# GNN kernel, layer 0: VectorE evicts two of each step's 21 tiles of counts, ScalarE the other 19

### Which function is being tuned?

```python
msgs = x[edge_src]
summed = jax.ops.segment_sum(msgs, edge_dst, num_segments=n)
cnt = jax.ops.segment_sum(jnp.ones_like(edge_dst, dtype=x.dtype), edge_dst, num_segments=n)
neigh_mean = summed / jnp.maximum(cnt, 1.0)[:, None]
h = jnp.concatenate([x, neigh_mean], axis=1)
return jax.nn.relu(h @ W + b)
...
```

### What was edited?

VectorE copies the counts of tiles 6 and 14 of each step, each one directly after it has written the one-hots of tile 9 or 17. TensorE's wait before a count product goes to the semaphore of the engine that evicts the tile three before. The table of low parts gets a buffer of its own, and the mask of the last gathered chunk may now end inside a row of it; with this kernel's sizes it is the same region as before.

```diff
@@ -30,9 +30,15 @@
 CHUNK0 = P * C0
 E0 = ND * T * P
 I0 = -(-(E - E0) // CHUNK0)
-MASKED0 = (E0 + I0 * CHUNK0 - E) // C0
-assert E0 + I0 * CHUNK0 - E == MASKED0 * C0 and I0 >= ND + 2 and I0 <= P
+TWICE0 = E0 + I0 * CHUNK0 - E
+MASKED0 = [(TWICE0 // C0, TWICE0 % C0, C0)] + [(TWICE0 // C0 + 1, 0, TWICE0 % C0)] * (TWICE0 % C0 > 0)
+assert I0 >= ND + 2 and I0 <= P
 RING = 3
+BY_DVE = (6, 14)
+DVE_UPTO = [sum(t <= k for t in BY_DVE) for k in range(T)]
+ACT_UPTO = [k + 1 - DVE_UPTO[k] for k in range(T)]
+N_DVE, N_ACT = len(BY_DVE), T - len(BY_DVE)
+assert max(BY_DVE) + RING < T
 assert T % RING == 0
 D = 6
 LO, HI = 125, 100
...
@@ -377,6 +384,12 @@
 
             first = (j // NQ) * QN + j % NQ
             return slice(first, first + NQ * (NP - 1) + 1, NQ)
+
+        def counts_of(slot, k):
+            return counts[0:LO, slot, 0:HI * TD].rearrange("p (b h e) -> p b h e", b=2, e=TD)[:, :, :, k * D:k * D + D]
+
+        def counted_in(k):
+            return ps[0:LO, PS_COUNT[k % RING]:PS_COUNT[k % RING] + 2, 0:KEYS // 2].rearrange("p b (h d) -> p b h d", d=D)
 
         @block.sync
         def _(sp):
...
@@ -559,7 +572,7 @@
             act.wait_ge(rest, 1)
             nc.scalar.activation(h3[0:NP, :, F:2 * F], h_sb[0:NP], ACT.Copy).then_inc(split, 1)
 
-            act.sem_inc(evacuated, RING)
+            act.sem_inc(evacuated, N_ACT)
             act.sem_inc(act2_done, 1)
             act.sem_inc(scaled, 2 * NG)
             act.sem_inc(copied, 1)
...
@@ -578,16 +591,14 @@
                 if k == 0:
                     act.wait_ge(dense, m + 1)
                 act.wait_ge(counted, m * T + k + 1 + RING)
-                nc.scalar.activation(
-                    counts[0:LO, slot, 0:HI * TD].rearrange("p (b h e) -> p b h e", b=2, e=TD)[:, :, :, k * D:k * D + D],
-                    ps[0:LO, PS_COUNT[k % RING]:PS_COUNT[k % RING] + 2, 0:KEYS // 2].rearrange("p b (h d) -> p b h d", d=D),
-                    ACT.Copy).then_inc(evacuated, 1)
+                nc.scalar.activation(counts_of(slot, k), counted_in(k), ACT.Copy).then_inc(evacuated, 1)
 
             def dense_step(r, n, s, slot, use, then):
                 m = r * ND + s
                 if in_range(s, 0, ND):
                     for k in range(T):
-                        evacuate(m, slot, k)
+                        if k not in BY_DVE:
+                            evacuate(m, slot, k)
             walk(act, passes0, dense_step, lambda r: act.wait_ge(L0.opened, r + 1), count=I0, tail=TAIL0)
 
             norm_help(1)
...
@@ -661,6 +672,7 @@
             dve.sem_inc(L0.added, 1)
             dve.sem_inc(dense_added, 2)
             dve.sem_inc(dense_out, 1)
+            dve.sem_inc(dve_evacuated, N_DVE)
             dve.sem_inc(L1.added, 1)
             dve.sem_inc(feats, 2 * NG)
             dve.sem_inc(prod_b, 2 * NG)
...
@@ -841,9 +853,10 @@
                 start = base[:, s:s + 1] if isinstance(s, int) else base[:, bass.ds(s, 1)]
                 nc.vector.tensor_tensor(local[:, 0:tiles], edges, start.broadcast_to([P, tiles]), ALU.subtract).then_inc(L.based, 1)
                 dve.wait_ge(L.based, n + 1)
+                for upto, first, after in masked:
+                    nc.vector.memset(local[0:upto, first:after], -1.0).then_inc(L.masked, 1)
                 if masked:
-                    nc.vector.memset(local[0:masked, 0:tiles], -1.0).then_inc(L.masked, 1)
-                    dve.wait_ge(L.masked, r + 1)
+                    dve.wait_ge(L.masked, (r + 1) * len(masked))
                 nc.vector.tensor_tensor(out, columns, local[:, 0:tiles].unsqueeze(2).broadcast_to([P, tiles, W]),
                                         ALU.is_equal).then_inc(L.onehot, 1)
 
...
@@ -906,6 +919,11 @@
                 nc.vector.tensor_scalar(hot_lo[:, k % RING], iota16[:, 0:P], lo_now[:, slot, k:k + 1], None, ALU.is_equal)
                 nc.vector.tensor_scalar(hot_key[:, k % RING], iota16, code_now[:, slot, k:k + 1], None, ALU.is_equal).then_inc(hot, 1)
 
+            def evacuate(m, slot, k):
+                dve.wait_ge(counted, m * T + k + 1 + RING)
+                dve.wait_ge(dense, m + 1)
+                nc.vector.tensor_copy(counts_of(slot, k), counted_in(k)).then_inc(dve_evacuated, 1)
+
             def add_rows(n, s, m_added):
                 at = window(s)
                 dve.wait_ge(L0.scattered, n + 3)
...
@@ -937,6 +955,8 @@
                 for k in range(T):
                     if full:
                         hot_of(m, slot, k)
+                        if k - RING in BY_DVE:
+                            evacuate(m, slot, k - RING)
                     if k == 0 and in_range(s, 2, ND + 2) and not is_early(s):
                         take_dense(s - 2, m - 2)
                     if k == 1 and not is_first(s):
...
@@ -946,7 +966,7 @@
                     if k == T // 2:
                         dve.wait_ge(L0.dst_in[slot], use * 16 + 16)
                         dve.wait_ge(L0.scattered, n + 2)
-                        one_hot(L0, r, n, s, onehot0, dst_sb[:, slot, 0:C0], MASKED0 if last else 0)
+                        one_hot(L0, r, n, s, onehot0, dst_sb[:, slot, 0:C0], MASKED0 if last else [])
                 if last:
                     add_rows(n, s, (r + 1) * ND + 2)
             walk(dve, passes0, dense_step, at_end=end_layer0, count=I0, tail=TAIL0)
...
@@ -1148,7 +1168,11 @@
 
             def count(m, k):
                 pe.wait_ge(hot, m * T + k + 1)
-                pe.wait_ge(evacuated, m * T + k + 1)
+                before, round_ = (k - RING, 1) if k >= RING else (T - RING + k, 0)
+                if before in BY_DVE:
+                    pe.wait_ge(dve_evacuated, (m + round_) * N_DVE + DVE_UPTO[before])
+                else:
+                    pe.wait_ge(evacuated, (m + round_) * N_ACT + ACT_UPTO[before])
                 for b in range(2):
                     ins = nc.tensor.matmul(ps[:, PS_COUNT[k % RING] + b, 0:KEYS // 2], hot_lo[:, k % RING],
                                            hot_key[:, k % RING, b * (KEYS // 2):(b + 1) * (KEYS // 2)], start=True, stop=True)
...
@@ -1156,7 +1180,8 @@
 
             def times_h(c, slot, k):
                 if k == 1:
-                    pe.wait_ge(evacuated, c * T + T + RING)
+                    pe.wait_ge(evacuated, c * N_ACT + 2 * N_ACT)
+                    pe.wait_ge(dve_evacuated, c * N_DVE + 2 * N_DVE)
                     pe.wait_ge(dense_out, c + 1)
                 for j in range(PIECES[k].start, PIECES[k].stop):
                     ins = nc.tensor.matmul(ps[:, PS_DENSE, 0:NH3], counts[0:LO, slot, j * TD:j * TD + WIDE],
```

More of the change, by code:

```diff
@@ L231, in gnn @@
         code_tab = h_flat[:, 0:TILES]
-        lo_tab = h_flat[:, TILES:TILES + (TILES + 1) // 2].bitcast(f16)
+        lo_tab = sb("lo_tab", [P, TILES], f16)
         dense_sb = sb("dense_sb", [P, NH3])
@@ L330, in gnn @@
         coded, split, rest, h3_ready = sem("coded"), sem("split"), sem("rest"), sem("h3_ready")
-        picked, hot, counted, evacuated = sem("picked"), sem("hot"), sem("counted"), sem("evacuated")
+        picked, hot, counted = sem("picked"), sem("hot"), sem("counted")
+        evacuated, dve_evacuated = sem("evacuated"), sem("dve_evacuated")
         dense, dense_out, spotted, placed, dense_added = (sem(t) for t in ("dense", "dense_out", "spotted", "placed", "dense_added"))
@@ L1007, in products @@
                 dve.wait_ge(L1.scattered, n * NG + NG)
-                one_hot(L1, r, n, s, onehot[:, slot], dst_sb[:, slot], MASKED if is_last(s) else 0)
+                one_hot(L1, r, n, s, onehot[:, slot], dst_sb[:, slot], [(MASKED, 0, C)] if is_last(s) else [])
                 def vectors_by_sh1(g):
```

### What did one profiled run look like?

The page is one execution under the profiler, slowest core; times in us unless marked ns, Lnnn a source line. Parts: engine busy times, 40 slices in busy tenths (PEclk is TensorE's granted clock), DMA queues, the critical chain, the costliest instruction groups (busy, mean ns, idle before and its releaser), DMA issues.

```text
span 5904.1 us, 135401 instructions
## 1 busy us (share of the span) xinstructions
PE 4808.0 (81%) x38742; PEld 3058.2 (52%) x38742; DVE 4287.2 (73%) x10857; ACT 3407.0 (58%) x10769; POOL 4337.9 (73%) x4403
## 2 busy tenths in 40 slices
PE   0888888888858888888888888888888888888887
PEld 0676676677654444444444444444444444444444
DVE  4888888888836777777767777777777777777776
ACT  0788888888815555555555555555555555555554
POOL 1777777777747777777777777777777777777775
PEclk9999999999959999998989988998998999899998
DMA  3000000000011111111111111111111111111111
GB/s 69 12 13 13 13 13 13 13 13 13 13 20 19 18 19 19 18 19 19 18 19 19 19 19 19 19 18 19 19 18 19 19 18 19 19 19 18 19 19 24
DMA packets 525313, 109.97 MB, mean 19 GB/s; under 512 B 450464, under 2 KB 521369, under 8 KB 525150
## 3 DMA queue, kind: packets, MB, share of 16 engines
q0 software_dynamic: 140288, 71.94, 8.3%
q1 hardware_dynamic: 384348, 37.45, 5.1%
q10 hardware_dynamic: 642, 0.17, 0.0%
HBM read 104.35 MB, written 4.81 MB: 18 GB/s over the span
## 4 chain that ended last, share of the span: by engine, by line
POOL 50%; issue 21%; PE 14%; DMA 5%; ACT 3%; DVE 3%; POOLq 1%; DVEq 0%; SPq 0%; ACTq 0%
POOL rows L514 50%; PE ps L1263 6%; DMA rows<-h_dram,src_sb 4%; PE ps L1249 2%; ACT shared L631 1%; PE ps L1224 1%; DVE both L1034 1%; DMA src_sb<-in_src 1%; PE ps L1232 1%; ACT shared L629 1%; PE ps L1204 1%; PE ps L1244 1%; PE ps L1272 1%; PE ps L1279 1%; POOLq L141 0%
## 5 line engine op out<-in xcount | busy, mean ns | idle before, releaser
L514 POOL DMA_INDIRECT rows<-h_dram,src_sb x4372 | 4307.8, 985 | 1470.3 <-issue 1448.4
L1263 PE MATMUL ps<-both,onehot 128*56 128x256 f32 x6456 | 1756.6, 420 | 0.0
L1027 DVE TENSOR_TENSOR both<-ps,shared 128x768 f32<-128x768 f32 x807 | 771.7, 956 | 849.1 <-PE ps L1249 788.7
L581 ACT ACTIVATE both<-ps 125x600 bf16<-125x600 f32 x2079 | 1228.8, 695 | 239.0 <-PE ps L1153 235.7
L1263 PEld LDWEIGHTS ps<-both,onehot 128*56 128x56 f32 x6456 | 842.1, 141 | 737.1 <-issue 299.9
L627 ACT ACTIVATE shared<-rows 128x32 f32<-128x32 f32 x807 | 187.2, 232 | 1655.3 <-DMA rows<-h_dram,src_sb 1650.9
L631 ACT ACTIVATE shared<-rows,sh_sb 128x24 f32<-128x24 f32 x3228 | 1006.1, 312 | 0.0
L1153 PE MATMUL ps<-shared,act 128*128 128x300 bf16 x4158 | 877.6, 296 | 108.4 <-DVE shared L907 86.8
L629 ACT ACTIVATE shared<-rows,sh_sb 128x8 f32<-128x8 f32 x3228 | 921.1, 285 | 0.0
L1249 PE MATMUL ps<-w_sb,act 64*128 64x256 f32 x6456 | 831.9, 377 | 0.0
L907 DVE TENSOR_SCALAR shared<-both,code_now 128x600 bf16<-128x600 f16 x2079 | 822.5, 396 | 0.0
(11 more groups left out here) (157 smaller groups left out, 3567.0 us busy)
## 6 DMA issues: line engine op xcount, KB each, us to landing
rows<-h_dram,src_sb POOLq DMA_INDIRECT x4372, 2.4
rad_sb<-in_edge_attr SPq DMA_DIRECT2D x538, 24.0 KB
sh_sb<-in_edge_attr SPq DMA_DIRECT2D x269, 24.0 KB
src_sb<-in_src SPq DMA_DIRECT2D x269, 6.0 KB
dst_sb<-in_dst SPq DMA_DIRECT2D x269, 6.0 KB
h_dram<-h_sb SPq DMA_DIRECT2D x8, 390.6 KB
src_sb<-in_src SPq DMA_DIRECT2D x104, 5.5 KB
dst_sb<-in_dst SPq DMA_DIRECT2D x104, 5.5 KB
```

The lines of the kernel that those rows point to most:

```text
L514: pool.indirect_dma_start(out=rows[:, slot, c, 0:F], out_offset=None, in_=h_dram[k], in_offset=bass.IndirectOffsetOnAxis(ap=src_sb[:, slot ...
L581: nc.scalar.activation(counts[0:LO, slot, 0:HI * TD].rearrange("p (b h e) -> p b h e", b=2, e=TD)[:, :, :, k * D:k * D + D], ps[0:LO, PS_C ...
L1027: nc.vector.tensor_tensor(prod[slot][:, ts, 4 * B:7 * B].rearrange("p t (g w u) -> p t g w u", g=3, w=MUL), weights_of(slot, g)[:, :, 0:3 ...
L1263: ins = nc.tensor.matmul(ps[0:W, PS_SUM, 0:4 * B], onehot[:, slot, c], features, start=(c == 0), stop=(c == C - 1))
```

### How fast was the old version?

| what | value |
| --- | --- |
| measured, median of 3 | 5911.37 us (5910.34 to 5920.21) |
| profiled execution, its own time | 5905.9 us |
| its span | 5904.1 us |
| busy share of the span | PE 81%, PEld 52%, DVE 73%, ACT 58%, POOL 73% |
| ACT L581, evictions of counts | 2079, 1228.8 us busy |
| DVE L907 and L906, one-hots | 2079 each, mean 396 and 289 ns |
| PE L1153, count products | 4158, mean 296 ns |

### Faster or slower?

New time over old: 1.0138, so slower.

| what | before | after |
| --- | --- | --- |
| median of 3 | 5911.37 us | 5992.87 us (5988.28 to 6005.69) |
| ratio | | 1.0138, 95% interval 1.0109 to 1.0167 |
| profiled execution, its own time | 5905.9 us | 5992.87 us |
| its span | 5904.1 us | 5991.1 us |
| first to last one-hot of the dense steps | 1456.6 us | 1534.7 us |

A forecast was written before the change was run, and what follows sets the result against it. GpSimd's 11 gathers were taken to bound each of layer 0's 99 dense steps at 14.87 us; the copies' delay about used up TensorE's 1.2 us wait, summing to zero, so 5914 us was expected, between 5900 and 5938 us.

The forecast's parts named there:

- The gathers set the pace of the kernel before: Layer 0 dense steps: GpSimd's 11 gathers, 1.35 us each, fill 14.87 us a step, and TensorE waits for their rows.
- Two evictions fewer are worth nothing on ScalarE: ScalarE in dense steps: losing two of 21 evictions, 0.59 us each, only lengthens its 2.4 us wait for TensorE.
- A copy takes VectorE 0.75 us: VectorE in dense steps: 600 elements out of PSUM estimated at about 0.75 us, two copies at 1.5 us a step.
- TensorE's 1.2 us wait for rows is the room for a delay: TensorE in dense steps: the copies' delay about uses up its 1.2 us wait, summing to zero while GpSimd stays slowest.
- The 1.5 us is partly absorbed, for VectorE is ahead late in a step: Late in a dense step: a tile handed over there should be partly absorbed, though much of the 1.5 us delays TensorE.
- VectorE has the idle time for the copies, 13.7 us busy in a step of 14.87: VectorE in dense steps: busy 12.2 us, idle 2.7 us; with the copies 13.7 us, still under 14.87.
- The way to a slower kernel: Dense steps: delay passes TensorE's 1.2 us slack by 0.3 us over 99 steps, 5941 us; slower by over 0.2%, chance 0.35.
- The other slow way: GpSimd in dense steps: VectorE's extra work slows the gathers, 1.047 us each against 985 ns over the whole kernel.
- A faster kernel would need shorter gathers, and nothing shortens them: GpSimd's gathers: only shorter ones could speed the kernel, and nothing here shortens them; faster by over 0.2%, chance 0.12.
- handing over: Rival in the experiments: passing tiles between two evicting engines, ScalarE and VectorE, costs time; no chance given.
- TensorE's split wait: Part of the handing-over rival: TensorE waiting on two engines' evictions costs time; no chance given.
- The moved table: Rival: giving the table of low parts its own buffer, which moves buffers behind it, costs; about 5930 us, no chance given.

### Why was the prediction wrong?

The main cause: VectorE's two copies of 770 ns stand where TensorE waits for VectorE's next one-hots, or for the copy itself. They lengthen the dense chain (one-hots, count products, evictions) by 1.30 us a step, and only 0.51 us of that was hidden behind GpSimd's gathers. The other 0.79 us, over 99 steps, is the 78 us by which the dense steps grew. Three numbers show it: with 8 of the 11 gathers a step the chain of the kernel before took 14.20 us a step where the whole took 14.71; with the copies it takes 15.50; and with the same copies put behind the one-hots of tiles 19 and 20 it took 14.38 in the fastest of ten executions, and the kernel ran 0.26% faster than before by the medians.

Of the 78 us some 11 came back behind the dense steps, where fewer gathers were left to wait for, so layer 0 grew by 67 us. The two profiled executions differ by 87 us, the medians by 81. The other 20 us of the 87 stand in layer 1, which the change does not touch; why stays open.

Point by point:

- The gathers set the pace of the kernel before: right. Taking three of eleven away made it 1.2% faster.
- Two evictions fewer are worth nothing on ScalarE: right. Its wait for TensorE only grew, from 2.4 to 3.6 us a step.
- A copy takes VectorE 0.75 us: right, 0.770 us.
- TensorE's 1.2 us wait for rows is the room for a delay: this is the step that failed. With 8 gathers instead of 11 the kernel before showed a room of 0.51 us a step (0.58 once the gathers had fallen behind). While TensorE waited for rows, VectorE was held too: it waited 0.8 us a step for TensorE to sum them, and so got no further ahead. With fewer gathers TensorE's wait for one-hots rose from 1.3 to 2.2 us a step. A wait that goes away hands part of its time to the next one.
- The 1.5 us is partly absorbed, for VectorE is ahead late in a step: hardly, and this is the second step that failed. 1.30 of 1.54 us came through, and the copy of tile 14 alone added 0.65 us to the bare chain.
- VectorE has the idle time for the copies, 13.7 us busy in a step of 14.87: the sum was near, 13.3 us measured, and proved nothing. Of its idle time 1.3 us a step is one wait, for the dense result behind the last tile. Copies behind tiles 9 and 17 leave that wait as it was, 1.3 us before and after. Copies just before it fill it, and it fell to nothing.
- The way to a slower kernel was seen, passing the slack, but sized at 0.3 us a step with 5941 us. It was 0.79 us, and 5993.
- The other slow way, gathers slowed by VectorE, did not happen: their mean length went from 1.046 to 1.012 us.
- A faster kernel would need shorter gathers, and nothing shortens them: wrong in its second half. With the copies at the end of the step the gathers took 1.010 us, and 11 of them with their gaps of 0.306 us fill 14.5 us instead of 14.87. That let its fastest execution go below the old pace; the gathers of a typical one have no trace.

The rivals: handing over and TensorE's split wait are not the main cause, since operations of the same length that hand nothing over cost 60 of the 81 us, and real copies at the end of the step cost nothing. The moved table alone measured 0.9998. The split wait does seem to have a small price. Where TensorE waits for the one-hots of tile 11, its count product starts 57 to 58 ns (median) after the one-hot has ended in each of the four kernels in which ScalarE evicts all tiles, and 129 to 131 ns after it in each of the four in which VectorE evicts some. With three to four such waits a step this is an estimated 0.2 us a step, or 20 us over the dense steps. That would be most of the 21 us between the change and the kernel with the idle operations; no run tried it by itself. The traces of these two differ by 12.6 us in the dense steps.

### What carries over to other kernels?

An engine's wait for the slowest engine is not the room that the rest of the chain has: the same lateness can hold the other engines of the chain too. Measure the room by taking work from the other, limiting engine; here it was 0.51 us where the wait read 1.2 us. Work moved to an engine with idle time is free only if it stands in the wait itself: ask in which instruction's wait the idle time lies, and put the work directly ahead of that instruction. Small costs that hide in the same room can't be judged one by one, as 21 and 13 us alone became 81 us together.

### What did the runs show of the hardware?

How long GpSimd takes over the same gather depends on what VectorE does beside it. The timeline of the kernel after, POOL and DVE (start us, us):

```profile
1000.33 0.77 DVE L925 CAST both<-ps 125x600 bf16<-125x600 f32 x1
...
1000.42 0.94 POOL L527 DMA_INDIRECT rows<-h_dram,src_sb  x1 [0.30 <-issue]
...
1005.56 1.12 POOL L527 DMA_INDIRECT rows<-h_dram,src_sb  x1 [0.30 <-issue]
...
1005.79 0.77 DVE L925 CAST both<-ps 125x600 bf16<-125x600 f32 x1
...
1015.96 0.78 DVE L925 CAST both<-ps 125x600 bf16<-125x600 f32 x1
1016.02 0.95 POOL L527 DMA_INDIRECT rows<-h_dram,src_sb  x1 [0.30 <-issue]
```

Beside a copy out of PSUM a gather can keep its shortest time, 0.94 us. The one at 1005.56 took 1.12 us, but it ran beside one-hots too, before and after the copy, and 1.12 us are also seen beside one-hots alone. From 400 to 1600 us no gather of this kernel took over 1.30 us. The kernel with the operation on two SBUF inputs in the copy's place:

```profile
1009.39 1.82 POOL L515 DMA_INDIRECT rows<-h_dram,src_sb  x1 [0.30 <-issue]
1009.62 0.77 DVE L943 TENSOR_TENSOR scratch<-k_sb 125x600 bf16<-125x600 f32 x1
...
1014.27 1.13 POOL L515 DMA_INDIRECT rows<-h_dram,src_sb  x1 [0.30 <-issue]
1014.95 0.77 DVE L943 TENSOR_TENSOR scratch<-k_sb 125x600 bf16<-125x600 f32 x1
```

Here the first gather took 1.82 us, 0.88 us over the shortest, and the second, in which the operation began 0.68 us after the start instead of 0.23, took 1.13 us. The Trainium skill, "SBUF — State Buffer", section "SBUF: two separate sides", says that GpSimd's operations and VectorE's exclude each other on a shared port pair, for a whole instruction, when VectorE's is in a two-port mode, or has two SBUF inputs and GpSimd's reads SBUF. The length of 1.82 us agrees with that, as the 0.88 us more is near the 0.77 us of the whole operation. The same section gives the ports to whichever starts first, and this the trace does not show: the gather began first in both cases, yet VectorE's operation kept its 0.77 us and the gather grew. That the same operation cost the other gather 0.2 us shows that it depends on when in the gather it falls. The Trainium skill, "VectorE: DVE Perf Modes", section "Why PSUM operands drop a tier", says that an operand in PSUM rules out the two-port mode, and the 0.94 us beside two of the copies agree. Why the gathers became shorter on average with the copies, 1.012 against 1.046 us, while the one-hots stayed as many, was not tried by itself; a shift of the one-hots against the gathers would do it, and stays a guess.
